# Three attention layers rewritten in units of two heads, with four score banks and a batch-end output projection

## What was changed

A unit is now a pair of heads j, worked in two slots (a = 0, 1). All four score tiles of a slot (two heads, two row tiles) are computed at the slot's start into four banks. The two banks of `y_ps` are given up for that: the outputs of a batch's pairs are kept in SBUF (`oT` with PAIRS + 1 places) and projected at the batch's end in two chunks ("y") that go through the front bank. At most one input-side piece (k or v, q, x0, x1) is in the front bank at a time, as before. The LayerNorm's elementwise steps move from DVE to GpSimd and run two batches ahead; the residual is loaded again from DRAM instead of being copied from `x_sb`. The second mask, row sums and reciprocals go by half heads. The number of matmuls per head is as before.

```diff
+    PAIRS = heads // 2
+    PAIRS_ALL = BATCHES * PAIRS
+    H_AHEAD = 4
+    LAST = HEADS_ALL + 4
+    BEFORE = [("h", 0, 0), ("h", 0, 1), ("k", 0, 0), ("q", 0, 0), ("k", 1, 0), ("q", 1, 0), ("v", 0, 0)]
+    if PAIRS == 2:
+        BEFORE += [("h", 1, 0), ("h", 1, 1)]
...
+    def slot_chunks(j):
+        at = {}
+        if exists(j + 2):
+            at["k"] = ("k", j + 2, 0)
+        if (j + 1) // 2 < GROUPS:
+            at["v"] = ("v", (j + 1) // 2, (j + 1) % 2)
+        x = None
+        if j % PAIRS == 1 and j > PAIRS:
+            x = "y", j // PAIRS - 1
+        elif batch_due(j, H_AHEAD) is not None:
+            x = "h", batch_due(j, H_AHEAD)
+        if x:
+            at["x0"] = (*x, 0)
+        if exists(j + 2):
+            at["q"] = ("q", j + 2, 0)
+        if x:
+            at["x1"] = (*x, 1)
+        return at
...
-        oT = [sb(f"oT{i}", [P, ROWS], F32R) for i in (HI, LO)]
-        scores_ps = psum("scores_ps", [P, 2, ROWS])
+        oT = [sb(f"oT{i}", [P, PAIRS + 1, ROWS], F32R) for i in (HI, LO)]
+        scores_ps = psum("scores_ps", [P, 4, ROWS])
         pT_ps = psum("pT_ps", [P, 2, ROWS])
         front_ps = psum("front_ps", [P, ROWS])
         oT_ps = psum("oT_ps", [P, ROWS])
-        y_ps = psum("y_ps", [P, RT, DIM])
...
+        def tiles_of(j, group):
+            return [(2 * j + a, 2 * group + m, 4 * (2 * j + group) + 2 * a + m) for a in range(2) for m in range(2)]
...
             def _(pool):
...
+                def slot(h):
+                    j, a = h // 2, h % 2
+                    if a == 0:
+                        if own_norm and batch_due(j, H_AHEAD + 1) is not None:
+                            centre(batch_due(j, H_AHEAD + 1))
+                        if batch_due(j, H_AHEAD) is not None:
+                            norm_last(batch_due(j, H_AHEAD))
+                        if batch_due(j, 3) is not None:
+                            make_mask(batch_due(j, 3), 0)
+                    elif exists(j - 1):
+                        output_sum(j - 1)
+                    if exists(j + 1):
+                        normalise(j + 1, a, 0)
+                    if a == 0 and (j + 1) % PAIRS == 0 and exists(j):
+                        residual(j // PAIRS)
+                    if a == 1 and exists(j - 1):
+                        output_lo(j - 1)
+                    if exists(j + 1):
+                        normalise(j + 1, a, 1)
+                    if a == 1:
+                        if batch_due(j, 3) is not None:
+                            make_mask(batch_due(j, 3), 1)
+                        if own_norm and batch_due(j, H_AHEAD) is not None:
+                            hT_rest(batch_due(j, H_AHEAD))
...
             def _(act):
...
+                def slot(h):
+                    j, a = h // 2, h % 2
+                    at = slot_chunks(j)
+                    def chunk(name, half):
+                        if a == half and name in at and at[name][0] != "y":
+                            front(at[name])
+                    def next_exps(n):
+                        if exists(j + 1):
+                            exps(j + 1, a, n)
+                    if is_head(h - 2):
+                        copy_output(h - 2)
+                    next_exps(0)
+                    next_exps(1)
+                    chunk("x0", 1)
+                    pT_first(h, 0)
+                    chunk("k", 0)
+                    next_exps(2)
+                    pT_first(h, 1)
+                    chunk("q", 1)
+                    next_exps(3)
+                    pT_first(h, 2)
+                    chunk("v", 0)
+                    if a == 1 and exists(j - 1):
+                        output_hi(j - 1)
+                    pT_first(h, 3)
+                    chunk("x1", 1)
...
             def _(dve):
...
+                def slot(h):
+                    j, a = h // 2, h % 2
+                    at = slot_chunks(j)
+                    def chunk(name, half):
+                        if a == half and name in at:
+                            front(at[name])
+                    if exists(j + 1):
+                        for n in range(4):
+                            mask_scores(j + 1, a, n)
+                    chunk("x0", 1)
+                    if exists(j + 1):
+                        recip(j + 1, a, 0)
+                    pT_rest(h, 0)
+                    chunk("k", 0)
+                    if a == 0:
+                        norm_steps(j, 0, 1)
+                    pT_rest(h, 1)
+                    chunk("q", 1)
+                    if a == 0:
+                        norm_steps(j, 2, 3)
+                    pT_rest(h, 2)
+                    if exists(j + 1):
+                        recip(j + 1, a, 1)
+                    chunk("v", 0)
+                    if a == 0:
+                        norm_steps(j, 4)
+                    pT_rest(h, 3)
+                    chunk("x1", 1)
...
             def _(pe):
...
+                def front_y(chunk):
+                    _, n, part = chunk
+                    if part == 0:
+                        pe.wait_ge(oT_lo, PAIRS * (n + 1))
+                    for m in range(2):
+                        q = 2 * part + m
+                        for l, (i, j) in enumerate(PASSES):
+                            for p in range(PAIRS):
+                                mm = nc.tensor.matmul(
+                                    bank(chunk)[:, m * DIM:(m + 1) * DIM],
+                                    oT[i][:, (n * PAIRS + p) % (PAIRS + 1), q * P:(q + 1) * P], wout[j][:, p],
+                                    start=(l + p == 0), stop=(l == 2 and p == PAIRS - 1))
+                    return mm
...
+                def scores(j, group):
+                    if group == 0:
+                        pe.wait_ge(front_read, through("q", j, 0))
+                    first = 4 * (2 * j + group)
+                    for m in range(2):
+                        if first > 0:
+                            pe.wait_ge(masked, first - 1 + m)
+                        q = 2 * group + m
+                        for n, (i, l) in enumerate(PASSES):
+                            for a in range(2):
+                                own = slice(a * HEAD, (a + 1) * HEAD)
+                                mm = nc.tensor.matmul(
+                                    scores_ps[:, 2 * m + a], qT[i][own, j % 2, q * P:(q + 1) * P], kT[l][own, j % 2],
+                                    start=(n == 0), stop=(n == 2))
+                                if n == 2:
+                                    mm.then_inc(scores_done, 1)
...
+                def slot(h):
+                    j, a = h // 2, h % 2
+                    at = slot_chunks(j)
+                    def chunk(name, half):
+                        if a == half and name in at:
+                            front(at[name])
+                    if exists(j + 1):
+                        scores(j + 1, a)
+                    chunk("x0", 1)
+                    for t in range(RT):
+                        times_values(h - 1, t)
+                        transpose(h, t)
+                        if t == 0:
+                            chunk("k", 0)
+                        if t == 1:
+                            chunk("q", 1)
+                        if t == 2:
+                            chunk("v", 0)
+                    chunk("x1", 1)
```

More of the change, by code:

```diff
@@ L121, in chunks_of @@
[L121 to L141, removed]
@@ new lines, in exists, with is_head, batch_due @@
+    def exists(j):
+        return 0 <= j < PAIRS_ALL
+    def is_head(h):
+        return 0 <= h < HEADS_ALL
+    def batch_due(j, lead):
+        n = (j + lead) // PAIRS
+        return n if (j + lead) % PAIRS == 0 and n < BATCHES else None
+    def slot_chunks(j):
[16 more added lines that the diff above has]
+        return at
@@ new lines, in attention_layer, with through, acted, bank_of @@
+    CHUNKS = BEFORE + [c for j in range(PAIRS_ALL + 2) for c in slot_chunks(j).values()]
+    NUMBER = {c: n for n, c in enumerate(CHUNKS)}
+    def through(*chunk):
+        return NUMBER[chunk] + 1
+    def acted(chunk):
+        return sum(c[0] != "y" for c in CHUNKS[:NUMBER[chunk] + 1])
+    def bank_of(chunk):
+        n = NUMBER[chunk]
+        return n % 4 if n < len(BEFORE) else 0
+    def bank_before(chunk):
+        earlier = [n for n in range(NUMBER[chunk]) if bank_of(CHUNKS[n]) == bank_of(chunk)]
+        return earlier[-1] + 1 if earlier else 0
@@ L220, in attention_layer @@
         centred = sem("centred")
-        first_mean_done = sem("first_mean_done")
         eps_scaled = sem("eps_scaled")
@@ L308, in _, with make_mask @@
                 nc.gpsimd.memset(minus_half[:], -0.5).then_inc(exponent_made, 1)
[L310 to L318, removed]
+                def make_mask(n, half):
+                    part, b = slice(2 * half, 2 * half + 2), n % 2
+                    pool.wait_ge(adj_loaded[b], n // 2 * 16 + 16)
+                    if n >= 2:
```

(203 more changed lines are left out.)

469 lines of the change are left out of this document (199 added, 270 removed).

## The program it belongs to

```python
h = relu(layernorm(x)); x = x + attention(h, adj, L0)              # 4 heads of 64
h = relu(layernorm(x)); x = x + attention(layernorm(h), adj|eye, L1)  # 8 heads of 64, own gamma and beta
h = relu(layernorm(x)); x = x + gated_layer(h, adj, L2)
h = relu(layernorm(x)); x = x + attention(h, adj, L3)              # 4 heads of 64

def attention(h, mask, w):
    q, k, v = h @ Wq, h @ Wk, h @ Wv                # split in heads
    sim = where(mask, q @ k.T * HEAD ** -0.5, -max)
    return softmax(sim) @ v @ Wo + bo
```

## Where the time went without the edit

| | |
|---|---|
| time, median of three | 4121.98 us |
| the profiled execution: its own time / its span | 4128.53 us / 4126.8 us |
| PE busy | 3833.7 us (93%) |
| DVE busy | 2573.8 us (62%) |
| ACT busy | 2607.5 us (63%) |
| POOL busy | 1930.2 us (47%) |
| DMA share, mean rate | 7.7%, 26 GB/s |

### Its profile

One profiled execution on the slowest core, in us unless ns is written; L12 is line 12 of the kernel. 1 busy time (PEld: TensorE's weight loads), 2 busy tenths in 40 slices (PEclk: granted clock), 3 DMA queues, 4 the chain that ended last, 5 costly groups with the idle time before them and its releaser, 6 DMA issues. The chain is left out here.

```text
span 4126.8 us, 61033 instructions
## 1 busy us (share of the span) xinstructions
PE 3833.7 (93%) x21540; PEld 3019.8 (73%) x21540; DVE 2573.8 (62%) x5812; ACT 2607.5 (63%) x5267; POOL 1930.2 (47%) x2065
## 2 busy tenths in 40 slices
PE   7999995999999999997899999999999996999998
PEld 5777773777777677775788888888888884777776
DVE  6777775777777777774444444444444444777776
ACT  5787774778788788785344444444444442777776
POOL 3555553555555555553233343333334332555554
PEclk9999997999999999998899999999999997999999
DMA  1101101000000000001000000000000001010110
GB/s 43 35 30 39 33 25 53 16 19 14 22 19 21 19 14 21 19 6 64 26 26 19 18 19 18 19 23 32 19 18 19 18 11 45 21 39 32 34 39 21
DMA packets 117896, 106.18 MB, mean 26 GB/s; under 512 B 5488, under 2 KB 116208, under 8 KB 117616
## 3 DMA queue, kind: packets, MB, share of 16 engines
q1 hardware_dynamic: 117616, 102.39, 7.7%
HBM read 68.82 MB, written 33.55 MB: 25 GB/s over the span
## 5 line engine op out<-in xcount | busy, mean ns | idle before, releaser
L369 POOL TENSOR_SCALAR L_probs<-L_probs,L_row_recip 128x512 f32<-128x512 f32 x1024 | 695.9, 699 | 539.4 <-DVE L_row_recip L607 537.7
L467 ACT ACTIVATE L_pT<-L_pT_ps 128x512 fp32r<-128x512 f32 x1024 | 607.9, 595 | 397.4 <-PE L_pT_ps L740 390.5
L458 ACT ACTIVATE L_probs<-L_probs,L_row_shift 128x512 f32<-128x512 f32 x1024 | 733.3, 718 | 45.9 <-DVE L_row_shift L599 39.9
L624 DVE TENSOR_TENSOR L_pT<-L_pT_ps,L_pT 128x512 fp32r<-128x512 f32 x1024 | 698.8, 682 | 83.2 <-ACT L_pT L467 82.0
L754 PE MATMUL L_oT_ps<-L_pT,L_v_sb 128*128 128x512 f32 x2048 | 718.5, 432 | 3.9 <-ACT L_oT_part L441 3.9
L1161 POOL TENSOR_TENSOR L_a<-L_a_full,L_a 128x512 fp32r<-128x512 f32 x256 | 335.8, 1312 | 816.2 <-ACT L_a_full L1211 816.0
L599 DVE CUSTOM_DVE_ANT_0 L_probs<-L_scores_ps,L_mask 128x512 f32<-128x512 f32 x1024 | 656.8, 678 | 18.1 <-PE L_scores_ps L727 17.9
L740 PE MATMUL L_pT_ps<-L_ident,L_probs 128*128 128x128 f32 x4096 | 627.8, 276 | 28.8 <-DVE L_pT L624 25.5
L740 PEld LDWEIGHTS L_pT_ps<-L_ident,L_probs 128*128 128x128 f32 x4096 | 499.1, 141 | 197.4 <-DVE L_pT L624 52.5
L727 PE MATMUL L_scores_ps<-L_kT,L_qT 64*128 64x512 f32 x3072 | 510.3, 433 | 77.8 <-DVE L_row_shift L599 73.5
L1209 ACT ACTIVATE L_a<-L_a_full 128x512 fp32r<-128x512 f32 x256 | 161.9, 632 | 665.6 <-DVE L_a_full L1325 665.4
(11 more groups left out here) (135 smaller groups left out, 5734.5 us busy)
## 6 DMA issues: line engine op xcount, KB each, us to landing
L_x_sb<-x SPq DMA_DIRECT2D x64, 512.0 KB, 3.9
x<-L_res SPq DMA_DIRECT2D x48, 512.0 KB, 2.9
L_adj_sb<-adj SPq DMA_DIRECT2D x48, 256.0 KB, 4.2
L_res<-x SPq DMA_DIRECT2D x16, 512.0 KB, 3.9
out<-L_res SPq DMA_DIRECT2D x16, 512.0 KB, 2.9
L_adj_sb<-adj_t SPq DMA_DIRECT2D x16, 256.0 KB, 4.2
L_probs<-L_qkv SPq DMA_DIRECT2D x2, 768.0 KB, 7.2
L_probs<-L_qkv SPq DMA_DIRECT2D x1, 1536.0 KB, 9.3
```

Of the source, the lines that this page charges most:

```text
L369: nc.gpsimd.tensor_scalar(part, part, row_recip[:, k % 4, q:q + 1], 1.0, ALU.mult, ALU.mult,).then_inc(probs_ready, 1)
L458: nc.scalar.activation(part, part, ACT.Exp, bias=row_shift[:, h % 4, q:q + 1], scale=-1.0, accum_out=row_sum[:, h % 4, q:q + 1],).then_inc ...
L467: nc.scalar.activation(pT[HI][:, t], pT_ps[:, t % 2], ACT.Copy).then_inc(pT_hi, 1)
L624: nc.vector.tensor_tensor(pT[LO][:, q], pT_ps[:, q % 2], exact(pT[HI][:, q]), ALU.subtract).then_inc(pT_lo, 1)
```

## Forecast, written ahead of the run

The prediction took TensorE to bound the attention layers, with only its idle time to win. From 4122 us it took off 60 and 40 and added 26 and 26, giving 4074 us, within 3995 to 4165 us.

## On the chip

New time over old: 0.9615, so faster.

The kernel after takes 3964.6 us (median of four runs, 3963.2 to 3967.2) against 4122.5 us: a ratio of 0.9615, 95% interval 0.9601 to 0.9628, or 158 us less. The forecast was 4074 us, within 3995 to 4165 us.

The account below looks back on a forecast made before the run.

Parts of the forecast that it names:

- the step that failed: Attention layers: TensorE is the limit and every matmul stays, so only its idle time, some 5%, can be won.
- The normalised rows: Layers 0 and 3: TensorE's 1.9 us wait per batch before transposing goes; 32 batches gain about 60 us.
- GpSimd's added rows: GpSimd's extra LayerNorm work was claimed to lie off the path, adding nothing to the time.
- DVE's waits in layer 1: TensorE's waits on DVE before scores and transposes, 25.2 and 17.9 us: most of both goes, gaining 40 us.
- The terms given back: Time added because TensorE's work is less even: 26 us in layer 1 and 26 us at slot starts.
- ACT's eviction and two copies at a slot's start: Each slot's start: 1.8 us of ACT work hardly covered by two score groups; 0.1 us in 256 slots, 26 us.
- layer 1's uneven slots: Two slots a batch where ACT needs 7.6 us against TensorE's 6.8: 0.8 us given back 32 times, 26 us.
- The strongest way to a slower kernel: DVE masking four tiles delays transposes, chaining each slot: half a microsecond in 256 slots, 4202 us; slower by over 0.2%: 0.28.

## Afterwards

### Why the prediction was wrong

**The main cause, and the step that failed.** The forecast said that the change keeps every matmul, so only TensorE's idle time, some 5%, can be won. The matmuls are the same 21540, but TensorE's busy time fell by 155 us (3833.7 to 3678.5), almost the whole gain of 158 us, while its idle time stayed at 293 and 287 us. A matmul's price hangs on what stands beside it. The scores are 64-row matmuls in a stream of 128-row ones; after transposes going in costs 0.18 us, and leaving costs 0.19 us. Before, each head had two such visits, six matmuls each; four score banks make it one visit of twelve. With one 128-row matmul put between the two groups of the new kernel, TensorE's busy time was 92.3 us higher (0.36 us a slot) and the kernel 47.6 us slower than with the same matmul ahead of both; with a 64-row one between them the kernel was only 7.0 us slower than with the 128-row one ahead. That is the cause that the runs show most directly: 92 us of PE time, of which 48 us reached the kernel's time when the break was put back and most of the rest fell into a wait for ACT. The Trainium skill ("TensorEngine Tiling (Array Packing)", Key Properties) says that changing the tiling mode, and not just the tile, drains TensorE. The runs agree in that the change of height costs time, 0.36 us for one way in and out; whether it goes into a drain or into weight loads that no longer overlap, they do not show. The forecast priced TensorE by the mean of all its matmuls in layer 1 (760.41 us for 4695) and never by the start-to-start time of neighbours, where the four transposes take 0.35 us before other work and 0.53 us before scores.

**The projection: not shown.** Some 50 us of the fall in busy time are left beside the scores' 92 us and the 10 us that early normalised rows alone bring in layers 0 and 3. The longer projection runs are the candidate: from start to start their matmuls cost 0.15 to 0.18 us each in runs of three and 0.122 us in a run of 24. With starts read over 200 us of layer 1 it is 0.158 against 0.120 us, 0.038 times 1536, or an estimated 58 us, but part of that is the way into the scores counted again, as three of them take 0.54 us before scores and 0.44 us before the front. And a cheaper run was no saving elsewhere. In the old slot order joining the twelve projection matmuls of a pair made the kernel 92 us slower, and 53 us slower when the normalised rows came early. The busy time of the projection's own group fell by 92 and 94 us in these two, nearly as much as in the new kernel (96 us, 307.3 to 211.1), yet TensorE's busy time rose, by 42 and 25 us. TensorE also waited longer: for DVE before the scores 95.2 us instead of 73.5, and 106.4 instead of 75.1. No run parts the projection in the new order, so what it brings there stays open.

**The normalised rows, forecast 60 us in layers 0 and 3: close.** With LayerNorm's last step moved to GpSimd and nothing else, layers 0 and 3 took 52 us less, of which 10 us is busy time: TensorE had run at half clock after some of these waits. But layer 1 took 18 us more, with TensorE waiting 11.6 us for GpSimd's normalised probabilities instead of 0.8 us, and the kernel gained 24 us (34 us in the profiled execution); the forecast had put GpSimd's added rows off the path.

**DVE's waits in layer 1, forecast 40 us: partly gone, and replaced.** In 800 us of layer 1 the waits before scores and transposes were 21.9 and 17.7 us; after, 8.7 us is left of them. In their place TensorE waits 28.1 us for ACT's copy of the weighted values and 12.3 us for the front bank. Idle time there rose from 39.6 to 55.1 us. The forecast's 40 us was also too small for its own mechanism: its two rows begin at 1000 us, while layer 1 begins before 730 us, and over the whole layer these waits were 33.2 and 24.7 us.

**The terms given back, forecast 52 us.** The mechanism was right: ACT's eviction and two copies at a slot's start end later than the scores do, the wait for them is 67.5 us over the whole kernel where 3.9 us was before. But it was priced at 26 us, and layer 1's uneven slots at another 26, which do not show apart from it. In sum the forecast's idle terms, 100 won and 52 given back, came out as 6 us won; the forecast missed because a gain of 155 us stood outside its sum.

**The strongest way to a slower kernel** was a chain from scores through four masks back to the transposes, half a microsecond a head. It did not come: the transposes' waits are 23.7 us in the whole kernel, less than before (28.8 us), and those on DVE 13.8 us instead of 25.5.

**The account.** Of 161 us of span, 102 are in layers 0 and 3, 48 in layer 1, 12 in the starts and ends. In layers 0 and 3 that is 80 us of TensorE's busy time and 22 us of its idle time; early normalised rows alone brought 10 and 42 us there in the old order, so other waits took back 20 us of idle time. In layer 1 it is 67 us of busy time less and 19 us of idle time more. Per head the busy time that the regrouping took off is then about 0.55 us in layers 0 and 3 (70 us, 128 heads) and 0.52 us in layer 1 (67 us, 128 heads): much the same everywhere, 0.36 us of it shown for the scores and the rest open.

### What to carry to other kernels

A matmul count is not a price: read the time from one run's start to the next start, for each pair of neighbours, and look for short runs of another tile height among full-height ones; parting two that were joined cost 0.36 us each time here. Do not take the fall of one group's busy time for a saving: joined projections lowered theirs by 94 us while TensorE's rose by 25. Before a run is lengthened, ask which engine must feed what comes behind it: joining the projection's matmuls lost 92 us in the old order. Removed waits can come back as others: here ACT, which feeds TensorE, was busy 662 of 800 us in layer 1, and TensorE's idle time there rose, so count such gains at a discount.

### What the runs showed of the hardware

With a 64-row matmul of 128 columns inside the 64-row scores, 0.80 us pass from the first score to the second group, some 0.1 us more than the 0.70 us of six scores alone (in the timeline its start and the next group's are both at 1309.54). With a 128-row one of the same columns it is 1.16 us, 0.36 us more.

TensorE's clock fell after a wait of only 1.87 us. Layer 0 of the kernel before, stretches of 2 us (PE busy first, granted clock third from the end):

```profile
346.00:348.00 2.00, 0.23 (x2) 0.26 (x3) 2.00 (x7) 1.81 (x4) 0.00 (x0) 0.98 0.00 0
348.00:350.00 2.00, 2.00 (x9) 1.70 (x8) 2.00 (x4) 1.36 (x4) 0.01 (x1) 0.50 0.15 45
350.00:352.00 2.00, 2.00 (x10) 1.19 (x9) 0.99 (x4) 0.60 (x1) 1.26 (x1) 0.67 0.69 228
352.00:354.00 2.00, 2.00 (x16) 1.71 (x14) 1.57 (x5) 1.09 (x2) 2.00 (x3) 1.00 0.01 2
```

After the idle stretch it ran at 0.50, the lower of its two levels (1.2 of 2.4 GHz), and was back at 1.00 by 352 us. Of 13 waits of this length in this layer (1.87 to 1.90 us), three were followed by such a fall. With the projections of the kernel before joined the waits were 2.37 to 2.39 us long, the fall came after all 13, and the clock of 100:600 was 0.96. With the rows early there was none in layer 0 (1.00), but in layer 1 the clock was at 0.50 in the window 1046:1048 us after four waits of 0.64, 0.34, 1.17 and 0.62 us in the 8 us before it, none of them as long as 1.87 us.

LayerNorm's last step, subtract and multiply with two values per row on 128x256, takes GpSimd 1.22 us and takes DVE 0.41 to 0.43 us, while GpSimd's normalisation of 128x512, two multiplications with one value per row and a constant, takes 0.70 us. Half the elements took 1.75 times as long. The number of values per row explains little of that: in the kernel after, GpSimd centres the rows of layer 1 on 128x256 with one value per row and a constant (subtract, then maximum), and that takes 1.15 us.
